# Two-layer recurrent, attention and expert kernel: order of block 2's ranks in the first tail, and waits inside the scatter series of both layers

### Which function is being tuned?

```python
x = x + attn_a(layernorm(x))          # gated scan over 2048 tokens, layernorm, gate, output matmul
x = x + ffn(layernorm(x))             # first expert layer
x = x + attn_b(layernorm(x))          # linear attention
x = x + ffn(layernorm(x))             # second expert layer, same weights

def ffn(x):                           # 2048 tokens, 8 experts, 2 choices, 640 slots each
    logits = xt @ w_g
    top_v, top_i = top_k(logits, 2)
    exp_rank = cumsum(one_hot(top_i)) - 1      # first choices of all tokens rank ahead of second ones
    exp_mask = one_hot * (exp_rank < cap)
    exp_batches = einsum('tec,td->ecd', sec_mask, xt)   # rows gathered into slots
    h = gelu(exp_batches @ c_fc)
    exp_out = h @ c_proj
    out = cb_weight @ exp_out
```

### Which lines change?

Three edits. On GpSimd, `scatter` waits for more: in the first layer, block 1's second half (its first choices) waits until the last block's `turn_n` is done, and block 2 waits until the last block's `turn_rows` is done; in the second layer, the second halves of blocks 0, 1 and 2 wait for the next block's choice (block 0) or logits (blocks 1 and 2). On VectorE, in the turn `n` = 34 of the loop, `locate` of block 2 stands ahead of `ln_scale` and `normalise_late` of block 3. On TensorE, in the turn `n` = 33, the 28 transposes between `turn_o` of block 3 and `rank` of block 2 are taken out, and 20 stand behind that `rank`.

```diff
@@ scatter(k, c, n), GpSimd
                 if n == 0:
                     pool.wait_ge(index_ready, k * NB + c + 1)
                     pool.wait_ge(rows_made, k * NB + c + 1)
+                    if k == 0 and c == 2:
+                        pool.wait_ge(xn_turned[2], NB)
+                if n == TB and k == 0 and c == 1:
+                    pool.wait_ge(n_turned, NB)
+                if n == TB and k and c == 0:
+                    pool.wait_ge(chosen_ready, NB + 2)
+                if n == TB and k and c in (1, 2):
+                    pool.wait_ge(logit_mm, NB + c + 2)
                 if n == TB and c:
                     pool.wait_ge(second_put[(c - 1) % 2], 16 * TB * (k * NB // 2 + (c + 1) // 2))
@@ loop over n, VectorE
                 b = due(n, 10)
-                if b is not None:
+                if b is not None and b < NB - 1:
                     ln_scale(1, b, moments_o)
-                    if b == NB - 1:
-                        normalise_late()
                 b = due(n, 18)
                 if b is not None:
                     locate(0, b, ...)
+                b = due(n, 10)
+                if b == NB - 1:
+                    ln_scale(1, b, moments_o)
+                    normalise_late()
@@ loop over n, TensorE
                 b = due(n, 9)
                 if b is not None:
                     turn_o(b)
-                    if b == NB - 1:
-                        keep_warm(28, 1)
                 b = due(n, 17)
                 if b is not None:
                     rank(0, b, 5 if b < NB - 1 else 4)
+                    if b == NB - 2:
+                        keep_warm(20, 1)
```

### Where does the old version spend its time?

How to read it: one execution, slowest core, us unless ns; L and a number is a source line. 1 busy time by engine, 2 the same in 40 slices (tenths; PEclk the granted TensorE clock), 3 DMA queues, 4 the chain that set the end, 5 groups by cost and what they waited for, 6 DMA issues and landing times.

```text
span 496.0 us, 7944 instructions
## 1 busy us (share of the span) xinstructions
PE 437.6 (88%) x2774; PEld 302.2 (61%) x2774; DVE 297.0 (60%) x712; ACT 228.7 (46%) x351; POOL 256.9 (52%) x321
## 2 busy tenths in 40 slices
PE   7889697878798899999999999889888979999970
PEld 6544344334688788888966333334447968878850
DVE  4879789999650221424596999899985202122264
ACT  4776744443220344224047999878863023233220
POOL 5898685799758855455432000011647713455460
PEclk9889877787899999999999999999998999999995
DMA  5448470993161221215424433498001121221376
GB/s 139 138 134 285 138 257 33 293 316 112 45 214 43 78 78 59 77 58 195 140 74 101 102 95 93 100 257 264 23 32 50 55 70 51 76 62 56 94 244 178
DMA packets 50327, 60.87 MB, mean 123 GB/s; under 512 B 7152, under 2 KB 29296, under 8 KB 50288
## 3 DMA queue, kind: packets, MB, share of 16 engines
q1 hardware_dynamic: 42672, 47.50, 32.4%
q0 software_dynamic: 4608, 8.47, 5.3%
q10 hardware_dynamic: 3008, 4.40, 2.8%
HBM read 29.78 MB, written 25.31 MB: 111 GB/s over the span
## 4 chain that ended last, share of the span: by engine, by line
PE 48%; DVE 9%; issue 5%; ACT 5%; DMA 5%; POOL 4%; POOLq 0%; ACTq 0%; DVEq 0%
PE ps L1344 43%; DVE feat L1268 4%; POOL slots_x L494 3%; PE ps L1500 2%; PE ps L1348 2%; DMA last_got<-chosen_y 2%; ACT expo L850 1%; DMA xe<-slots_x 1%; DMA chosen_y<-ye,y_to 1%; ACT rows_x L689 1%; DMA slots_x<-rows_x,put_at 1%; ACT xnT L587 1%; DVE stats L1018 1%; POOL chosen_y L544 1%; DVE xres L1295 0%
## 5 line engine op out<-in xcount | busy, mean ns | idle before, releaser
L544 POOL DMA_INDIRECT chosen_y<-ye,y_to x80 | 78.6, 983 | 77.4 <-DVE ye L1214 53.2
L721 ACT ACTIVATE hT<-ps 128x640 f32<-128x640 f32 x64 | 45.0, 703 | 86.0 <-PE ps L1344 86.0
L1268 DVE SCALAR_TENSOR_TENSOR feat<-expo,ps 128x1024 f32<-128x1024 f32 x64 | 76.4, 1217 | 2.4 <-ACT expo L850 2.0
L1348 PE MATMUL ps<-ident 128*128 128x128 f32 x584 | 72.9, 285 | 5.3 <-DMA slots_x<-rows_x,put_at 3.2
L494 POOL DMA_INDIRECT slots_x<-rows_x,put_at x64 | 62.8, 981 | 28.4 <-issue 17.3
L850 ACT ACTIVATE expo<-ps,minus_one 128x1024 f32<-128x1024 f32 x64 | 70.4, 1115 | 11.5 <-PE ps L1344 7.6
L1344 PE MATMUL ps<-cproj_sb,hT 128*128 128x128 f32 x640 | 74.6, 275 | 0.2
L1344 PEld LDWEIGHTS ps<-cproj_sb,hT 128*128 128x128 f32 x640 | 73.0, 192 | 0.9 <-ACT hT L721 0.6
L1344 PE MATMUL ps<-xeT,cfc_sb 128*128 128x320 f32 x256 | 71.7, 433 | 2.1 <-DVE xeT L1179 2.1
L1348 PEld LDWEIGHTS ps<-ident 128*128 128x128 f32 x584 | 68.9, 148 | 7.5 <-DMA slots_x<-rows_x,put_at 4.1
L1179 DVE COPY xeT<-ps 128x640 f32<-128x640 f32 x16 | 13.2, 825 | 94.2 <-PE ps L1500 94.2
(11 more groups left out here) (230 smaller groups left out, 607.2 us busy)
## 6 DMA issues: line engine op xcount, KB each, us to landing
chosen_y<-empty_rows SPq DMA_DIRECT2D x32, 256.0 KB, 3.8
decay<-k_rows SPq DMA_DIRECT2D x30, 256.0 KB, 5.0
stk<-part SPq DMA_DIRECT2D x96, 64.0 KB, 2.0
slots_x<-empty_rows SPq DMA_DIRECT2D x16, 325.0 KB, 5.8
xe<-slots_x SPq DMA_DIRECT2D x16, 325.0 KB, 2.8
cfc_sb<-in_L_ffn_c_fc SPq DMA_DIRECT2D x2, 2048.0 KB, 9.5
got<-chosen_y SPq DMA_DIRECT2D x8, 256.0 KB, 5.6
got<-chosen_y ACTq DMA_DIRECT2D x8, 256.0 KB, 6.1
```

The source lines that it names most:

```text
L544: pool.indirect_dma_start(out=chosen_y[k], out_offset=bass.IndirectOffsetOnAxis(ap=y_to[:, b, i:i + 1], axis=0), in_=ye[:, b, i * D:(i + 1 ...
L721: act.activation(hT[:, b, f, :].rearrange("p (a n) -> p a n", a=2), ps[:, 2 + 2 * (f % 2):4 + 2 * (f % 2), 0:HALF], ACT.Gelu).then_inc(h_r ...
L1268: dve.scalar_tensor_tensor(out=feat[:, g % 4, :], in0=expo[:, g % 3, :], scalar=1.0, in1=flat(ps[:, pair, :]), op0=ALU.min, op1=ALU.max).t ...
L1348: pe.transpose(ps[:, bank, 0:P], ident[:], ident[:])
```

### What were the times without the change?

| | before |
|---|---|
| median of 3 runs | 496.1 us |
| profiled execution, own time | 497.73 us |
| profiled execution, span | 496.0 us |
| TensorE busy | 437.6 us (88%) |
| GpSimd busy | 256.9 us (52%) |
| VectorE busy | 297.0 us (60%) |
| scatters (L494) | 64, 981 ns each |
| mean granted TensorE clock | 0.942 |

### What happened to the run time?

Run time went up by 0.71%.

| | before | after |
|---|---|---|
| median of 42 runs each | 495.57 us | 498.6 us |
| ratio of the times, 95% interval | | 1.0071 [1.0056, 1.0085] |
| profiled execution, own time | 497.73 us | 497.31 us |
| profiled execution, span | 496.0 us | 495.6 us |
| GpSimd busy | 256.9 us | 257.4 us |

The kernel became 0.71% slower, 3.5 us by the ratio and 3.0 us by the medians. The two profiled executions show the opposite order, 496.0 and 495.6 us, and this has a plain cause: the part that the change doesn't touch differs between any two executions. The last block's turn_o starts at 127.91 us in the trace of before and at 124.66 in that of after; in the eight traces of this study it starts anywhere from 124.66 to 128.34. So a stage is measured from a landmark of its own: the first tail from the start of the last block's turn_o, the second layer's tail from its first scatter.

A forecast was written before the change was run, and what follows sets the result against it. The prediction took the series of scatters on GpSimd, 1.27 us each, to bound both tails. It summed 496.1 + 2.3 (first tail) + 0.9 (second layer) = 499.3, shaded to 499.0 us, between 495.8 and 501.6.

The forecast's parts named there:

- What bounds the two tails: Both layers' tails: experts start when the last scatter has landed; each scatter takes 1.27 us on GpSimd, whatever runs beside it.
- The reordering's gain: First tail: block 2's locating ahead of the normalisation brings the last block's routing 2.0 us earlier, put_at near 146.3, not 148.3.
- The loss in the first tail: First tail: block 2 waits for turn_rows; sixteen scatters in series from 141.2 put the last at 160.3, not 158.0: 2.3 us later.
- TensorE's new gap: First tail: TensorE idles some 5 us more while waiting; the transposes behind should bring its clock back before the experts begin.
- The second layer: Second tail: block 1's late second half starts block 2 0.9 us later; block 2's own break costs nearly nothing; 0.9 us lost.
- The 0.3 us taken off: Whole kernel: sum of 499.3 shaded to 499.0 us for small gains of engines sharing memory with the scatters.
- The other side: First tail: pause speeds last block's chain over 2 us beyond reordering, or release well before 141.2; about 495 us; faster-by-over-0.5% chance 0.15.

### Why was the prediction right?

The forecast was 499.0 us and slower; 498.6 us was measured. The main cause of the outcome: in the first layer's tail the new waits make GpSimd idle while its last sixteen scatters are still ahead of it. They take a turn of 1.27 us each, so that GpSimd and no longer the routing of the last block sets when the experts can start. With the two waits of the first layer taken out, the time fell from 498.60 to 494.73 us, and the last scatter moved from 31.9 to 27.8 us after the start of the last block's output transposes (`turn_o`). With only the reordering kept the kernel took 493.35 us against 495.67 before, so the change holds a real gain of 2.3 us by the medians (0.33% by the ratio, interval 0.08 to 0.57%) under a larger loss.

Point by point:

- **What bounds the two tails.** The prediction put it on the series of scatters, 1.27 us from start to start whatever runs beside it. In the two tails all eight traces agree, with 0.97 us of work and 0.30 us between two; only the first scatter of the second layer takes 1.39 us. The Trainium skill, in "Perfetto Trace Analysis", section "DMA Instruction — SWDGE (GPSIMD)", says that the profiled end of such an instruction is when the descriptors are written and not when the data have moved. The trace agrees: the last scatter starts at 156.53 and the load that waits for it starts at 159.11, 1.6 us after the 0.97 us are over.
- **The reordering's gain, 2.0 us at the last block's indices.** With the reordering alone it was 2.20 us there and 2.22 us at the start of the experts. In the traced execution of the whole change it was 2.65 us; 0.45 of that is no merit of the order, since the output transposes ran in 0.66 us instead of 1.12, at the higher clock.
- **The loss in the first tail, 2.3 us at the last scatter.** Measured 1.78 us in the trace of the whole change and 2.25 us in that of the kernel without the second layer's waits, whose output transposes took 1.12 us as before. The mechanism was as foretold: sixteen scatters in series from the release by the last block's row transposes. What the prediction left out is that block 1's pause alone would have cost most of it: with block 2's wait removed, the last of twenty scatters in series still starts 30.4 us after the start of the output transposes, against 27.8 without either wait, and the kernel took 497.16 us. Beside block 2's wait that pause adds nothing: in the whole change block 1's scatters are over and GpSimd idles 2.15 us more before block 2 is released. This is read from the trace; block 2's wait alone was not run.
- **TensorE's new gap of about 5 us, without cost.** It was 5.24 us. The granted clock then stood near half (the 1.2 GHz level) for about 3 us, and the 54 transposes that follow were through at 161.75, just as the experts' rows arrived at 161.84. With 44 more transposes to fill the gap the time was 498.70 us against 498.60, and the experts started 37.36 us after the start of the output transposes against 37.21. The Trainium skill, in "TensorE: Matmul & The Clock Gate", Part 1, says that the array's clock drops to 1.2 GHz after idling and comes back to 2.4 GHz under sustained work. The traces agree in both directions (0.51 behind the gap, 1.00 from 158 us on). The margin was thin, though: with block 2's wait removed the clock stayed at 0.50 for 6 us and the experts started 0.7 to 1.0 us later behind their last scatter than in the other kernels.
- **The second layer, 0.9 us.** The forecast was that block 1's late second half pushes block 2 back by 0.9 us, that block 2's own break costs nearly nothing more, and that all sixteen scatters from block 2 on then run in series to the end. This is the part that did not come out as told. With only the second layer's waits added, block 2 did start 0.83 us later (27.02 us after the layer's first scatter against 26.19), but the last block's indices were ready only at 37.03 us against 35.19, because TensorE's granted clock was 0.50 during its routing (16 transposes in 3.65 us instead of 1.94). GpSimd waited for them, and the last scatter would have been as late without any wait. In the whole change the same happened one block earlier: eight matmuls took 2.08 us instead of 1.23, block 2's indices and not block 1's break set its start, and block 2's break held its second half 0.76 us, as the logits that it asks for were later too (32.32 us after the first scatter instead of 31.25). An estimate for each trace, from the end of its put_at, 0.78 us to a start and 1.275 us a scatter, gives the waits' own cost: 0.8 us in the whole change and in its variant with more transposes, 1.0 us in the whole change without block 2's wait of the first layer, and nothing in the two traces whose last indices were late (the second layer's waits alone, and the whole change without both waits of the first layer). The 1.5 us by which the second layer's way grew in the trace of the whole change (52.09 against 50.55 from its first scatter to its experts) are therefore, by this estimate, about half the clock. In the times the cost is not resolved: +0.17% where these waits were added to the kernel before (interval -0.10 to +0.43%), +0.17% where they were added to the reordering, and below zero where they complete the whole change (1.0071 with them, 1.0090 without).
- **The 0.3 us taken off for engines that share memory with the scatters.** Nothing in the runs asks for it. The VectorE operations of the features take 1217 ns on the mean in both pages.
- **The other side**, that GpSimd's pauses would speed up the last block's chain by over 2 us beyond the reordering, didn't happen: with the reordering alone, where GpSimd never pauses by command, the last block's indices are ready 18.0 us after the start of the output transposes, as in the kernels with the pauses and the same clock there (18.0).

The measured difference is near the predicted one (3.0 us by medians and 3.5 by the ratio, against 3.2 in the sum). That the figures lie so close is partly luck: in the trace of the whole change the first tail lost less than foretold (1.85 us at the start of the experts against 2.3) and the second layer more (1.54 against 0.9), both with help of the clock. Added one after the other, the reordering gives -0.33%, the second layer's waits +0.17%, block 1's pause +0.50% and block 2's wait +0.37%; the last three steps have intervals of about 0.3 to 0.4% each way, so their order of size is carried by the traces and not by the times. Open remains what the second layer's waits cost in the time.

### What carries over to other kernels?

An engine that issues a fixed number of equal operations ahead of a barrier has a latest start: count back from the last input it waits for, and see that it is done with everything older by then. Here GpSimd had 3.55 us to spare before the last block's indices and 2.08 us after the reordering, and the two pauses together idled it for 5.9 us; idle time ahead of the old work is free only up to what there is to spare. When two edits come in one change, time them apart: 2.3 us of gain lay under 5 us of loss. And before a longer way in one trace is put down to a wait, look whether the inputs of the late step were themselves late: in the second layer they were, and the waits were at most part of the reason.

### What did the runs show of the hardware that had not been expected?

- A shorter idle gap can cost more at the lower clock than a longer one: behind 5.24 us of idling TensorE took 7.78 us for 54 transposes, behind 3.16 us of idling in another kernel 9.04 us, with the clock at 0.50 for 6 us.
- The clock also moves single steps of a short chain from run to run. Four transposes took 0.66 us (granted clock 1.00), 0.76 (0.77) or 1.12 us (0.50) at the same place of the program, and eight matmuls of the second tail from 1.16 to 2.08 us. Each of the eight traces has a stretch at the lower clock in the second tail's routing, but at another place: from 377 to 380 us in the kernel before, 373 to 378 in the whole change, 382 to 388 with the second layer's waits alone.
- From the last matmul that releases it to the start of a scatter, GpSimd needs 0.77 to 0.87 us (129.66 to 130.43, 136.52 to 137.39), nearly three times the gap of 0.30 us between two scatters. A scatter that starts as soon as its wait is over pays this.
- The start of the last block's turn_o varies by 3.7 us between executions of programs that are the same up to there, more than the change moves the time.
